# The last layer norm's scaling of the sorted experts: from ScalarE to GpSimd

## The diff under test

The scaling of each tile goes to GpSimd as one operation, (total - mean) * inverse, directly ahead of that tile's scatter. `shift`, its semaphore and VectorE's `negate` go, and so does ScalarE's `normalize`. GpSimd adds the bias two tiles ahead instead of three.

```diff
--- before.py
+++ after.py
@@ -2010,7 +2010,6 @@
         mean_var = core.sb("f_mean_var", [TILE, RING, 2], F32, st)
         log_var = core.sb("f_log_var", [TILE, RING], F32, st)
         inverse = core.sb("f_inverse", [TILE, RING], F32, st)
-        shift = core.sb("f_shift", [TILE, RING], F32, st)
         normed = core.sb("f_normed", [TILE, RING, D], F32, st)
         eps = core.sb("f_eps", [D, 1], F32, st)
         turned = core.ps("f_turned", [D, 2, PER, TILE], st)
@@ -2034,7 +2033,6 @@
         log_done = core.sem("f_log_done")
         inverse_done = core.sem("f_inverse_done")
         normed_done = core.sem("f_normed_done")
-        shift_done = core.sem("f_shift_done")
         eps_set = core.sem("f_eps_set")
         with nc.Block() as block:
 
@@ -2110,14 +2108,6 @@
                         act.wait_ge(normed_done, t - RING + 1)
                     nc.scalar.activation(inverse[:, t % RING:t % RING + 1], log_var[:, t % RING:t % RING + 1], ACT.Exp,
                                          scale=-0.5).then_inc(inverse_done, 1)
-
-                def normalize(t):
-                    act.wait_ge(shift_done, t + 1)
-                    if t >= RING:
-                        act.wait_ge(scattered[t % RING], 16 * (t // RING))
-                    nc.scalar.activation(normed[:, t % RING, :], total[:, t % RING, :], ACT.Identity,
-                                         bias=shift[:, t % RING:t % RING + 1],
-                                         scale=inverse[:, t % RING:t % RING + 1]).then_inc(normed_done, 1)
 
                 act.preload_act_table_set("natural_log_exp_and_others")
                 act.wait_ge(eps_set, 1)
@@ -2133,15 +2123,10 @@
                         last = nc.scalar.activation(low[:, t % 2, f, :], low_ps[:, t % 2, f * TILE:(f + 1) * TILE], ACT.Relu,
                                                     bias=weights[:, t % SLOTS, HIDDEN * D + f:HIDDEN * D + f + 1])
                     last.then_inc(low_done, 1)
-                    if t >= 3:
-                        normalize(t - 3)
                     if t >= 2:
                         invert(t - 2)
-                normalize(SORT_TILES - 3)
                 invert(SORT_TILES - 2)
-                normalize(SORT_TILES - 2)
                 invert(SORT_TILES - 1)
-                normalize(SORT_TILES - 1)
 
             @block.vector
             def _(dve):
@@ -2190,12 +2175,6 @@
                     if t >= RING:
                         dve.wait_ge(normed_done, t - RING + 1)
                     nc.vector.bn_aggr(mean_var[:, t % RING, :], stats[:, t % RING, :]).then_inc(mean_var_done, 1)
-
-                def negate(t):
-                    dve.wait_ge(inverse_done, t + 1)
-                    nc.vector.scalar_tensor_tensor(out=shift[:, t % RING:t % RING + 1], in0=mean_var[:, t % RING, 0:1],
-                                                   scalar=-1.0, in1=inverse[:, t % RING:t % RING + 1], op0=ALU.mult,
-                                                   op1=ALU.mult).then_inc(shift_done, 1)
 
                 nc.vector.memset(eps[:, :], EPS).then_inc(eps_set, 1)
                 fetch(0)
@@ -2213,12 +2192,8 @@
                     if t:
                         aggregate(t - 1)
                     add(t)
-                    if t >= 2:
-                        negate(t - 2)
                 spread_of(SORT_TILES - 1)
-                negate(SORT_TILES - 2)
                 aggregate(SORT_TILES - 1)
-                negate(SORT_TILES - 1)
 
             @block.gpsimd
             def _(pool):
@@ -2231,17 +2206,22 @@
                     nc.gpsimd.tensor_tensor(biased[:, t % RING, :], records[:, t, 0:D],
                                             b2[:, ds(e, 1), :].rearrange("p a n -> p (a n)"), ALU.add).then_inc(biased_done, 1)
 
-                def scatter(t):
+                def normalize(t):
+                    pool.wait_ge(inverse_done, t + 1)
+                    if t >= RING:
+                        pool.wait_ge(scattered[t % RING], 16 * (t // RING))
+                    nc.gpsimd.tensor_scalar(normed[:, t % RING, :], total[:, t % RING, :], mean_var[:, t % RING, 0:1],
+                                            inverse[:, t % RING:t % RING + 1], ALU.subtract, ALU.mult).then_inc(normed_done, 1)
                     pool.wait_ge(normed_done, t + 1)
                     nc.gpsimd.indirect_dma_start(out, bass.IndirectOffsetOnAxis(ap=records[:, t, D + 1:D + 2].bitcast(U32), axis=0),
                                                  normed[:, t % RING, :], None).then_inc(scattered[t % RING], 16)
 
-                for t in range(RING - 1):
-                    add_bias(t)
+                add_bias(0)
+                add_bias(1)
                 for t in range(SORT_TILES):
-                    if t + RING - 1 < SORT_TILES:
-                        add_bias(t + RING - 1)
-                    scatter(t)
+                    if t + 2 < SORT_TILES:
+                        add_bias(t + 2)
+                    normalize(t)
                 for r in range(RING):
                     pool.wait_ge(scattered[r], 16 * (SORT_TILES // RING))
```

## What the kernel has to compute

```python
def _L1_ffn_ref(x, gate_w, gate_b, w1, b1, w2, b2):
    ...
    topk_scores, topk_idx = jax.lax.top_k(scores, TOP_K)
    ...
    for i in range(E):
        wi = w_flat[:, i:i + 1]
        h = jax.nn.relu(jnp.einsum('nd,hd->nh', x_flat * wi, w1[i]) + b1[i])
        y = jnp.einsum('nh,dh->nd', h, w2[i]) + b2[i]
        out = jnp.where(wi > 0, y, out)
    return out.reshape(B, S, D)
...
x = _layernorm(x + _L0_attn_ref(x, ...), axis=-1)
x = _layernorm(x + _L0_ffn_ref(x, ...), axis=-1)
x = _layernorm(x + _L1_attn_ref(x, ...), axis=-1)
x = _layernorm(x + _L1_ffn_ref(x, ...), axis=-1)
```

## The kernel as it stood

| | before |
|---|---|
| median of three runs | 1809.21 us |
| the profiled execution | 1809.21 us |
| its span in the trace | 1807.4 us |
| TensorE busy, share of the span | 1558.9 us, 86% |
| VectorE busy | 1305.1 us, 72% |
| ScalarE busy | 1274.6 us, 71% |
| GpSimd busy | 524.2 us, 29% |
| first to last scatter, starts | 1720.53 to 1801.35 us |

### One profiled run, no edit

How to read it: one execution, slowest core, us unless ns; L and a number is a source line. 1 busy time by engine, 2 the same in 40 slices (tenths; PEclk the granted TensorE clock), 3 DMA queues, 4 the chain that set the end, 5 groups by cost and what they waited for, 6 DMA issues and landing times. The chain is left out here.

```text
span 1807.4 us, 38985 instructions
## 1 busy us (share of the span) xinstructions
PE 1558.9 (86%) x13976; PEld 841.3 (47%) x13976; DVE 1305.1 (72%) x1816; ACT 1274.6 (71%) x2406; POOL 524.2 (29%) x742
## 2 busy tenths in 40 slices
PE   5999999999979999999999999949999653672197
PEld 4555555555534444444344443337777221222187
DVE  3777777777679999999999999334555459655175
ACT  2777777777637998998899998838888477131177
POOL 0222222222144101100100111029989033113566
PEclk8999999999978999999999999879999866785599
DMA  2021100000013110010011000024554000022300
GB/s 79 22 87 52 52 21 19 17 18 17 17 31 111 26 27 4 13 31 10 5 30 34 16 25 4 1 45 100 83 83 71 15 0 0 0 111 76 97 30 32
DMA packets 40103, 68.40 MB, mean 38 GB/s; under 512 B 9192, under 2 KB 20208, under 8 KB 39472
## 3 DMA queue, kind: packets, MB, share of 16 engines
q1 hardware_dynamic: 34608, 59.87, 13.9%
q0 software_dynamic: 5376, 6.96, 1.4%
HBM read 32.56 MB, written 7.77 MB: 22 GB/s over the span
## 5 line engine op out<-in xcount | busy, mean ns | idle before, releaser
L903 ACT ACTIVATE m_probs<-m_ring 128x512 f32<-128x512 f32 x1024 | 543.3, 598 | 83.3 <-PE m_ring L825 67.8
L972 DVE TENSOR_REDUCE m_half_max<-m_pairs 128x2 f32<-128x1024 f32 x512 | 587.7, 1212 | 12.7 <-PE m_pairs L808 12.3
L387 DVE TENSOR_REDUCE a_neg_max<-a_scores 128x1 f32<-128x1024 f32 x257 | 310.4, 1214 | 91.1 <-PE a_scores L314 91.0
L375 ACT ACTIVATE a_probs<-a_scores,a_neg_max 128x1024 f32<-128x1024 f32 x256 | 285.1, 1114 | 123.5 <-DVE a_neg_max L387 123.5
L840 PE MATMUL m_acc<-m_probs,m_v_aug 128*32 128x256 f32 (+1 forms) x4032 | 330.7, 401 | 0.0
L825 PE MATMUL m_ring<-m_q_max,m_k 32*128 32x512 f32 x1024 | 319.6, 503 | 3.8 <-DVE m_q_max L986 2.9
L808 PE MATMUL m_pairs<-m_k,m_q 32*128 32x512 f32 x1024 | 264.1, 513 | 12.9 <-DVE m_half_max L972 9.6
L314 PE MATMUL a_scores<-a_q,a_k_own 64*128 64x512 f32 x516 | 260.1, 620 | 6.5 <-ACT a_probs L375 5.6
L314 PE MATMUL a_scores<-a_q,a_k_other 64*128 64x512 f32 x516 | 258.4, 620 | 0.7 <-ACT a_probs L375 0.2
L825 PEld LDWEIGHTS m_ring<-m_q_max,m_k 32*128 32x128 f32 x1024 | 146.5, 184 | 219.3 <-ACT m_probs L903 115.9
L422 POOL TENSOR_TENSOR a_scaled<-values,a_inv 128x128 f32<-128x128 f32 x256 | 102.1, 399 | 389.0 <-DVE a_inv L405 258.0
(11 more groups left out here) (257 smaller groups left out, 2097.7 us busy)
## 6 DMA issues: line engine op xcount, KB each, us to landing
e_gates<-sorted_results SPq DMA_DIRECT2D x64, 256.0 KB, 7.7
a_k_other<-a_k_own SPq DMA_DIRECT2D x66, 128.0 KB
m_k<-m_k_init SPq DMA_DIRECT2D x8, 512.0 KB, 3.9
m_q<-xT SPq DMA_DIRECT2D x8, 512.0 KB, 4.3
sorted_tokens<-q_blank SPq DMA_DIRECT2D x5, 544.0 KB, 6.4
f_records<-sorted_tokens SPq DMA_DIRECT2D x10, 272.0 KB, 4.9
e_w<-e_w_dram SPq DMA_DIRECT2D x1, 2064.0 KB, 8.1
xT<-x_t_dram SPq DMA_DIRECT2D x1, 2048.0 KB, 7.6
```

The source lines that it names most:

```text
L375: nc.scalar.activation(probs[:, g, :], scores[:, slot(h * G + g), :], ACT.Exp, bias=neg_max[:, g:g + 1], accum_out=total[:, g:g + 1]).then ...
L387: nc.vector.tensor_reduce(neg_max[:, i % G:i % G + 1], scores[:, slot(i), :], AX, ALU.max, negate=True).then_inc(max_done, 1)
L903: nc.scalar.activation(probs[:, u % SLOTS, head, :], ring[:, bank, :], ACT.Exp, scale=0.5).then_inc(ring_taken, 1)
L972: nc.vector.tensor_reduce(half_max[:, pair // PAIRS % 2, at:at + 2], pairs[:, pair % 2, :, :], AX, ALU.max).then_inc(pair_taken, 1)
```

## Expected

GpSimd was to bound the last stage at 1.80 + 0.35 + 0.10 = 2.25 us a tile; 39 loops, less 1.0 us, from an earlier first scatter put the last 3.5 us later: 1812 us, 8 in 10 between 1803 and 1821 us.

## Measured

Slower: a run takes 1.3% more time than it did.

| | before | after |
|---|---|---|
| median | 1810.32 us | 1834.7 us (1832.0 to 1836.98) |
| ratio to before | | 1.0133, 95% interval 1.0092 to 1.0175 |
| span of the profiled execution | 1807.4 us | 1834.2 us |
| first to last scatter, starts | 1720.53 to 1801.35 us | 1720.06 to 1828.05 us |
| between scatters, mean of 39 | 2.07 us | 2.77 us |

The kernel became slower by about 24 us. From the first to the last scatter it took 107.99 us instead of 80.82 us, 27.2 us more, and the two spans differ by 26.8 us, so the loss lies in the last stage.

What follows compares the result with a forecast made beforehand.

Steps and rivals of the forecast that it cites:

- That TensorE set the pace before, the bound moves from it to GpSimd, and the time freed on ScalarE and VectorE buys nothing: Last stage: TensorE's 2.2 us a tile, 2.0 us of it matmuls, gives way to a GpSimd loop of 2.25 us.
- That the first scatter comes earlier: Start of the last stage's scatters: the first near 1718.1 us instead of 1720.53 us, no longer waiting for ScalarE's turn.
- That the scaling costs GpSimd 0.35 us: GpSimd's new 128x128 operation per tile in the last stage: put at 0.35 us, between copy (291 ns) and addition (482 ns).
- That the scatter stays at 1.11 us: GpSimd's scatter in the last stage: 1.11 us of the old 1.80 us loop, carried unchanged into the new loop.
- That issue and the wait for GpSimd's own result come to 0.20 and 0.10 us: GpSimd's loop in the last stage: 0.20 us of issue as before, plus 0.10 us waiting on its own result.
- The sum: Last stage: 39 loops of 2.25 us, 87.8 us, less 1.0 us; last scatter at about 1804.9 us, 3.5 us later.
- The rival for the slow side: GpSimd's scaling costs 0.8 us, loop 2.7 us, kernel about 1830 us; slower by over 1% was given 0.09.

## Afterwards

### Why the prediction was wrong

**The main cause of the outcome is that GpSimd became the bound of the last stage, with 2.77 us per tile on the mean (2.82 us in the middle of the stage) where the pace had been 2.07 us (2.20 us in the middle), and that it did so by more than forecast because the scaling it was given took 0.80 us, not 0.35 us.** It is shown from both sides. Leaving the bias additions, 0.46 us per tile, off GpSimd brought the changed kernel from 1.0133 to 1.0041 of the kernel before (1834.7 and 1814.67 us) and its pace from 2.77 to 2.28 us. Adding one unread scaling per tile to the kernel before, in which ScalarE goes on normalizing, brought that from 1805.61 to 1827.79 us and its pace from 2.07 to 2.51 us. What is left between 2.50 us and 2.82 us in the middle is a scatter longer by 0.21 us and a wait of 0.11 us for GpSimd's own result. GpSimd had looked idle for 71% of the whole program, but in this stage its loop alone needed up to 1.80 us of the 2.20 us per tile, and of the 1.85 us per tile near the end.

- *That TensorE set the pace before, the bound moves from it to GpSimd, and the time freed on ScalarE and VectorE buys nothing*: right. ScalarE's busy time in a stretch of 20 us fell from 16.10 to 10.82 us and VectorE's from 14.28 to 10.34 us, while TensorE did 122 matmuls there instead of 157. The 2.2 us a tile that the forecast read for TensorE is the 2.20 us of the middle.
- *That the first scatter comes earlier*: right in kind. From the first bias addition to the first scatter it was 13.4 us before (1707.13 to 1720.53) and 11.6 us after (1708.46 to 1720.06), 1.8 us saved; 2.4 us were forecast. The missing 0.6 us is the first scaling, 0.97 us instead of 0.35 us.
- *That the scaling costs GpSimd 0.35 us*: this is the step that failed. It was priced between the plain copy, 0.29 us, and the two-input addition, 0.48 us, with no row for this form of operation. It took 0.80 us. That is 0.45 us per tile, over 39 tiles 17.6 us. With constants in place of the two per-partition operands it took 0.64 us, so 0.16 us are those operands. Why the other 0.64 us are more than twice a copy stays open.
- *That the scatter stays at 1.11 us*: the second term that was off. In the new loop VectorE's 0.43 us copy of the weights began 0.10 us ahead of 32 of the 40 scatters, and these took 1.27 us, 0.16 us more than forecast, over 39 tiles at most 6.2 us. The 1.11 us had itself been read from a scatter that met such a copy, begun 0.17 us ahead of it; that kernel's scatters without one took 0.98 us. With the copy on ScalarE the changed kernel's mean scatter fell from 1.225 to 1.095 us and its pace from 2.77 to 2.62 us per tile.
- *That issue and the wait for GpSimd's own result come to 0.20 and 0.10 us*: right, 0.28 us measured together. No row had set the 0.10 us for the wait. With the bias addition moved between the scaling and the scatter the 0.28 us fell to 0.17 us, so the wait is 0.11 us.
- *The sum.* Forecast was a loop of 2.25 us and a last scatter 3.5 us later than before; measured were 2.82 us and 26.7 us later. The difference of 0.57 us per loop is the two terms above, 0.45 and 0.16 us, less 0.04 us from issue and the bias addition. Of the 23.2 us by which the last scatter missed its forecast, 21.2 us lie in the 39 loops (107.99 us against 86.8 us) and 2.0 us in the first scatter's start.
- *The rival for the slow side*, 0.8 us for the scaling with a loop of 2.7 us and 1830 us, was in the main what happened: a scaling of 0.80 us, with the longer scatter on top. A kernel slower by over 1% had been given a chance of 0.09, though no row set the scaling's price: for an instruction form that the profile had never shown on this engine, 0.35 us was a guess between two others, and the range should have covered the dearer price.

VectorE's wait for the biased tile, 29.8 us between 1720 and 1815 us in the changed kernel, is not a cause of its own. With the bias added three tiles ahead instead of two it was 26.6 us over the same stretch, and the kernel took 1832.17 us, 1.0141 of the kernel before and the same within the interval.

### What to carry to other kernels

Before work is moved to an engine that looks free, its loop in that stage must be added up from start to start, issue gaps included: GpSimd was busy for 29% of this program, and yet in the stage that got the work its loop needed up to 1.80 us where a tile took 2.20 us, and 1.85 us near the end. A form of instruction that the profile has not shown on that engine should be priced by a run, or at the dearer end, since every tenth of a microsecond beyond the slack is paid once per tile. If an engine waits for a producer that never rests, more lead for the producer is no remedy: here it changed next to nothing, while taking work off the producer took most of the loss away. And an instruction's duration is read with what the other engines did at its start, as it can change with the timing: the scatter took from 0.96 to 1.28 us in these kernels.

### What the runs showed of the hardware that had not been expected

- GpSimd's scaling of a 128x128 tile in two arithmetic steps took 0.80 us with two per-partition operands and 0.64 us with two constants, beside 0.29 us for a copy and 0.46 to 0.48 us for an addition of two tiles.
- In the kernels with a scaling on GpSimd its scatter took 1.04 to 1.07 us when VectorE ran neither its copy of the weights nor its product of two SBUF operands at the scatter's start. VectorE operations that read PSUM, running at that moment, left it there too. A copy of the same weights on ScalarE left it at 1.07 us.
- How much a scatter was lengthened followed how much of the VectorE copy or product was left at its start: with 0.33 us left it took 1.25 to 1.28 us (the changed kernel, and the product with the copy on ScalarE), with 0.25 us left once 1.17 us and with 0.20 us left once 1.13 us (the unread scaling added), with 0.09 us left once 1.05 us (constants). A copy begun together with the scatter, from 0.01 us before to 0.08 us after its start, left it at 1.05 to 1.06 us.
- VectorE's copy, 0.43 us otherwise, was stretched as well: to between 0.92 and 1.00 us in most cases where it began 0.44 to 0.53 us into a scatter and ran on into the scaling (in the kernel without bias additions), and to 0.67 us where it began 0.79 us into one (with the bias addition in between). Which of the GpSimd instructions that it overlapped held it up is not separated. GpSimd's scaling took 0.94 to 1.00 us instead of 0.79 us where it began while such a copy was running.
- The scatters that met no such VectorE operation took 0.98 us in the kernel before where a bias addition stood ahead of them and 0.96 us where none did, but 1.04 to 1.07 us in all kernels with a scaling on GpSimd, also where VectorE had finished. No run here says why.
